# Last block of an attention + quantized FFN kernel: DMA transposes for tiles 8 to 13, FFNs moved later, a reordered tail

### What is the reference?

```python
x = x + attn(layernorm(x))        # (xn Q^T)(xn K^T)^T / 32, softmax over 4096 keys, times xn @ VO
h = layernorm(x)
a_scale = max(abs(h), axis=-1) + 1e-8
a = round(clip(h / a_scale * 127))                  # integers, exact in bf16
w_scale = mean(abs(W)) + 1e-8
w = clip(round(W / w_scale), -1, 1)
x = x + (a @ w^T) * (w_scale * a_scale / 127)
```

### What was edited?

Tiles 8 to 13 are transposed by the DMA as well, into one of two `aqT` buffers that alternate; TensorE transposes only tiles 14 and 15. Inside the last block a tile's FFN stands eight slots behind its V instead of six, and F12 leaves the block. The tail becomes V15, F12, first half of F13, T14, second half of F13, F14, T15, F15, where a half is 512 output columns. VectorE runs the chain of tile 14 to its scale ahead of tile 15's residual. Residual rows of tiles 10 to 15 (12 to 15 before) are loaded ahead into free space, one store earlier in the SP queue; transposes stand in the SP queue two tiles ahead of the store.

```diff
@@ -60,9 +60,6 @@
-TD = 8
 def st_share(n, slot):
     return share(NT, 16, 31, slot) if n == 0 else share(NT, 2, 31, slot)
@@ -73,8 +70,7 @@
 VO_SLOT = {(t // 4 + 1) * 32 + 8 * (t % 4) + 1: t for t in range(8)}
 VO_SLOT.update({97 + 4 * (t - 8): t for t in range(8, 14)})
 RS_SLOT = {k + (3 if t < 8 else 2): t for k, t in VO_SLOT.items()}
-AT_SLOT = {k + 4: t for k, t in VO_SLOT.items() if t >= TD}
-FF_SLOT = {k + (11 if t < 8 else 6): t for k, t in VO_SLOT.items() if t < 13}
+FF_SLOT = {k + (11 if t < 8 else 8): t for k, t in VO_SLOT.items() if t < 12}
 VC_SLOT = {120: (0, 1, 2), 121: (3,), 123: (4,), 125: (5,), 127: (6,)}
 LAST = 32 * NB
 WABS_SLOT = {8 + j // 2: (j - 1, j) for j in range(1, DC, 2)}
@@ -83,13 +79,14 @@
 WQ_SLOT = {16 + 2 * j: j for j in range(DC)}
-TL = NQ - 4
+TL = NQ - 6
 TC = NQ - 2
-TAIL = [("V", 15), ("F", 13), ("T", 14), ("F", 14), ("T", 15), ("F", 15)]
+TAIL = [("V", 15, None), ("F", 12, None), ("F", 13, 0), ("T", 14, None), ("F", 13, 1), ("F", 14, None),
+        ("T", 15, None), ("F", 15, 0), ("F", 15, 1)]
 PAIRS = [(k, "V", t, 4) for k, t in VO_SLOT.items()] + [(k, "F", t, 4 if t < 7 else 2) for k, t in FF_SLOT.items()]
 PAIRS = [x[1:] for x in sorted(PAIRS)]
-PAIRS += [("V", 14, 4), ("V", 15, 0), ("F", 13, 2), ("F", 14, 4), ("F", 15, 0)]
+PAIRS += [("V", 14, 4), ("V", 15, 0), ("F", 12, 2), ("F", 13, 4), ("F", 14, 2), ("F", 15, 0)]
 PAIR_OF = {(kind, t): b for kind, t, b in PAIRS}
@@ -127,7 +124,7 @@
         hx = [sb(f"hx{p}", [128, D]) for p in range(2)]
         hn = sb("hn", [128, D])
         aq = [sb(f"aq{p}", [128, D], BF16) for p in range(2)]
-        aqT = sb("aqT", [128, D], BF16)
+        aqT = [sb(f"aqT{p}", [128, D], BF16) for p in range(2)]
         KQT = sb("KQT", [128, DC * 128], BF16)
         ident = sb("ident", [128, 128], BF16)
         onesf = sb("onesf", [128, 128])
@@ -155,7 +152,7 @@
         PT0f = PT[0][:].bitcast(F32)
-        hxt = [PT0f[:, 1024 * r:1024 * (r + 1)] for r in range(4)]
+        hxt = [PT0f[:, 1024 * r:1024 * (r + 1)] for r in (0, 1, 2, 3, 6, 7)]
         hnt = [PT0f[:, 1024 * r:1024 * (r + 1)] for r in range(4, 6)]
         aTt = [OT[0][:, 1024 * r:1024 * (r + 1)] for r in range(2)]
@@ -163,7 +160,7 @@
             return hx[t % 2][:] if t < TL else hxt[t - TL]
         def aT_of(t):
-            return aqT[:] if t < TC else aTt[t - TC]
+            return aqT[t % 2][:] if t < TC else aTt[t - TC]
         pb = [es.enter_context(nc.psum_tensor(f"pb{k}", [128, 512], F32)) for k in range(8)]
         pbh = [p[:].bitcast(BF16) for p in pb]
@@ -173,7 +170,7 @@
         d_w = [sem(f"d_w{j}") for j in range(DC)]
         d_r = [sem(f"d_r{p}") for p in range(2)]
         d_o = [sem(f"d_o{p}") for p in range(2)]
-        d_t = [sem(f"d_t{r}") for r in range(4)]
+        d_t = [sem(f"d_t{r}") for r in range(6)]
         d_aT = [sem(f"d_aT{p}") for p in range(2)]
         a_hn, v_sc, g_round, a_aq = sem("a_hn"), sem("v_sc"), sem("g_round"), sem("a_aq")
         g_init, g_scaled, g_clip, g_xn = sem("g_init"), sem("g_scaled"), sem("g_clip"), sem("g_xn")
@@ -207,23 +204,28 @@
                 e.dma_start(out=hx[t % 2][:], in_=xb[128 * t:128 * (t + 1), :]).then_inc(d_r[t % 2], 16)
             def turn(t):
                 e.wait_ge(v_aq, t + 1)
-                if t:
-                    e.wait_ge(t_f, t)
-                e.dma_start_transpose(out=aqT[:].rearrange("p (c f) -> p c f", f=128),
+                if t >= 2:
+                    e.wait_ge(t_f, t - 1)
+                e.dma_start_transpose(out=aqT[t % 2][:].rearrange("p (c f) -> p c f", f=128),
                                       in_=aq[t % 2][:]).then_inc(d_aT[t % 2], 16)
             load(0)
             load(1)
             turn(0)
             for t in range(NQ):
-                if t + 1 < TD:
-                    turn(t + 1)
-                if t == 8:
+                if t == 7:
                     e.wait_ge(t_pv, 3 * DC)
                     e.wait_ge(g_sum, 3 * (NT - 1))
-                    for r in range(4):
+                    for r in range(6):
                         e.dma_start(out=hxt[r], in_=xb[128 * (TL + r):128 * (TL + r + 1), :]).then_inc(d_t[r], 16)
+                if t < 8:
+                    turn(t + 1)
+                elif t == 8:
+                    turn(9)
+                if 8 <= t < TC - 2:
+                    turn(t + 2)
                 if t == NQ - 1:
                     e.wait_ge(v_out, 2 * t + 1)
                     e.dma_start(out=y[128 * t:128 * (t + 1), 0:512], in_=hx_of(t)[:, 0:512]).then_inc(d_o[t % 2], 16)
@@ -413,10 +415,8 @@
                 own(e.tensor_scalar(out=hn[:], in0=hn[:], scalar1=s[:, 6:7], scalar2=MAGIC,
                                     op0=OP.mult, op1=OP.add))
                 settle()
-                if 2 <= t < TD + 2:
+                if t >= 2:
                     e.wait_ge(d_aT[p], 16 * (t // 2))
-                elif t >= TD + 2:
-                    e.wait_ge(t_aT, t - TD - 1)
                 e.tensor_scalar(out=aq[p][:], in0=hn[:], scalar1=MAGIC, scalar2=None,
                                 op0=OP.subtract).then_inc(v_aq, 1)
@@ -463,7 +463,7 @@
                 own(e.tensor_scalar(out=h, in0=h, scalar1=tst[:, 8 * t + 6:8 * t + 7], scalar2=MAGIC,
                                     op0=OP.mult, op1=OP.add))
                 settle()
-                e.wait_ge(t_aT, t - TD - 1)
+                e.wait_ge(d_aT[t % 2], 16 * (t // 2))
                 e.tensor_scalar(out=aq[t % 2][:], in0=h, scalar1=MAGIC, scalar2=None,
                                 op0=OP.subtract).then_inc(v_aq, 1)
@@ -505,12 +505,13 @@
                         out_rows(FF_SLOT[k])
             residual(14)
             stats(14)
+            back(14)
             residual(15)
-            back(14)
             stats(15)
-            out_rows(13)
+            out_rows(12)
             back(15)
             round_last()
+            out_rows(13)
             settle()
             out_rows(14)
             out_rows(15)
@@ -601,17 +602,13 @@
                 e.activation(out=s[:, 3:4], in_=s[:, 3:4], func=AF.Exp, scale=-0.5).then_inc(a_rstd2, 1)
             def evict_aT(t):
-                e.wait_ge(t_aT, t - TD + 1)
-                if t < TC:
-                    if t:
-                        e.wait_ge(t_f, t)
-                else:
-                    e.wait_ge(t_vo, TL)
+                e.wait_ge(t_aT, t - TC + 1)
+                e.wait_ge(t_vo, NQ - 4)
                 e.copy(out=aT_of(t), in_=pbh[6]).then_inc(a_aT, 1)
             def rounded():
                 e.wait_ge(g_round, 1)
-                e.wait_ge(t_aT, TC - TD - 1)
+                e.wait_ge(d_aT[TC % 2], 16 * (TC // 2))
                 e.activation(out=aq[TC % 2][:], in_=hnt[0], func=AF.Copy, bias=-MAGIC).then_inc(a_aq, 1)
             def centre(t):
@@ -641,14 +638,12 @@
                             weight_abs(j)
                     if k in RS_SLOT:
                         rstd2(RS_SLOT[k])
-                    if k in AT_SLOT and k < LAST:
-                        evict_aT(AT_SLOT[k])
             centre(14)
             rstd2(14)
             rounded()
+            evict_aT(14)
             centre(15)
             rstd2(15)
-            evict_aT(14)
             evict_aT(15)
         @block.tensor
@@ -770,36 +765,42 @@
                 if t == TC:
                     e.wait_ge(a_aq, 1)
                 else:
-                    e.wait_ge(v_aq, t + 1 if t < TC else t)
-                if t > TD:
-                    e.wait_ge(a_aT, t - TD)
+                    e.wait_ge(v_aq, t)
+                    e.wait_ge(a_aT, 1)
                 for j in range(DC):
                     last = e.transpose(pbh[6][:, 128 * j:128 * j + 128], aq[t % 2][:, 128 * j:128 * j + 128], ident[:])
                 last.then_inc(t_aT, 1)
+            def turned(t):
+                if t < TC:
+                    e.wait_ge(d_aT[t % 2], 16 * (t // 2 + 1))
+                else:
+                    e.wait_ge(a_aT, t - TC + 1)
             def ffn(t):
                 b = PAIR_OF["F", t]
-                if t < TD:
-                    e.wait_ge(d_aT[t % 2], 16 * (t // 2 + 1))
-                else:
-                    e.wait_ge(a_aT, t - TD + 1)
+                turned(t)
                 if t == 0:
                     e.wait_ge(a_wq, DC)
                 pair_free("F", t)
-                if t == NQ - 1:
-                    for oh in range(2):
-                        for j in range(DC):
-                            last = e.matmul(pb[b + oh][:], aT_of(t)[:, 128 * j:128 * j + 128],
-                                            wq[:, 1024 * j + 512 * oh:1024 * j + 512 * oh + 512],
-                                            start=(j == 0), stop=(j == DC - 1))
-                        last.then_inc(t_f, 1)
-                    return
                 for j in range(DC):
                     for oh in range(2):
                         last = e.matmul(pb[b + oh][:], aT_of(t)[:, 128 * j:128 * j + 128],
```

(18 more changed lines are left out.)

### What does the profiler show before the change?

One profiled execution on the slowest core, in us unless ns is written; L12 is line 12 of the kernel. 1 busy time (PEld: TensorE's weight loads), 2 busy tenths in 40 slices (PEclk: granted clock), 3 DMA queues, 4 the chain that ended last, 5 costly groups with the idle time before them and its releaser, 6 DMA issues.

```text
span 503.4 us, 8318 instructions; the slowest of 8 cores (497.5 to 503.4 us)
## 1 busy us (share of the span) xinstructions
PE 449.9 (89%) x2482; PEld 236.3 (47%) x2482; DVE 269.4 (54%) x500; ACT 189.5 (38%) x328; POOL 229.9 (46%) x170
## 2 busy tenths in 40 slices
PE   0368686699999999999999999999999999999966
PEld 0244343144444444444444444444466766667722
DVE  2769793467788771542606253342616344854182
ACT  0688897166735562423222132232220111111030
POOL 5898794178869888544343334454330000000000
PEclk9998788789999999999999999999999999999989
DMA  8988686920000000103031121303030622111012
GB/s 200 322 262 262 228 252 164 218 39 1 0 2 1 1 1 1 21 2 105 1 104 40 65 64 42 106 1 105 1 105 26 224 87 83 43 43 44 1 42 83
DMA packets 20186, 42.74 MB, mean 85 GB/s; under 512 B 9648, under 2 KB 9648, under 8 KB 20144
## 3 DMA queue, kind: packets, MB, share of 16 engines
q1 hardware_dynamic: 18960, 39.85, 24.8%
q0 software_dynamic: 1184, 2.36, 3.2%
HBM read 34.08 MB, written 8.39 MB: 84 GB/s over the span
## 4 chain that ended last, share of the span: by engine, by line
PE 86%; ACT 5%; issue 5%; DMA 2%; DVE 2%; POOLq 0%; SPq 0%; ACTq 0%; DVEq 0%
PE pb L706 33%; PE pb L717 11%; PE pb L751 10%; PE pb L799 10%; PE pb L698 6%; PE pb L679 5%; PE pb L670 4%; PE pb L661 3%; ACT PT L538 2%; DMA PT<-xb 2%; PE pb L792 1%; PE pb L777 1%; PE pb L763 1%; PE pb L730 1%; ACT xqT L545 0%
## 5 line engine op out<-in xcount | busy, mean ns | idle before, releaser
L706 PE MATMUL pb<-PT,xn 128*128 128x512 bf16 x768 | 195.8, 381 | 0.8 <-ACT PT L570 0.4
L272 POOL TENSOR_TENSOR ssum<-ssum,PT 128x512 f32<-128x512 f32 x120 | 138.6, 1155 | 98.1 <-ACT PT L570 89.2
L570 ACT ACTIVATE PT<-pb 128x512 bf16<-128x512 f32 x128 | 74.3, 598 | 143.0 <-PE pb L698 143.0
L706 PEld LDWEIGHTS pb<-PT,xn 128*128 128x128 bf16 x768 | 75.0, 98 | 93.3 <-issue 10.0
L320 DVE TENSOR_REDUCE pmax<-pb 128x1 f32<-128x512 f32 x128 | 85.5, 689 | 30.2 <-PE pb L679 29.8
L390 DVE SCALAR_TENSOR_TENSOR hx<-pb,rinv,hx 128x512 f32<-128x512 f32 x24 | 16.9, 746 | 99.4 <-PE pb L751 78.7
L717 PE MATMUL pb<-PT,xn 128*128 128x256 bf16 x512 | 59.0, 273 | 0.0
L661 PE MATMUL pb<-ident,xn 128*128 128x128 bf16 x256 | 24.6, 256 | 36.0 <-ACT xn L530 18.8
L751 PE MATMUL pb<-VOc,OT 128*128 128x512 bf16 x240 | 54.3, 379 | 0.0
L717 PEld LDWEIGHTS pb<-PT,xn 128*128 128x128 bf16 x512 | 49.9, 98 | 8.2
L257 POOL TENSOR_SCALAR xn<-PT,mv,rstd 128x1024 bf16<-128x1024 f32 x13 | 49.1, 3781 | 9.7 <-ACT rstd L526 9.7
(11 more groups left out here) (88 smaller groups left out, 356.1 us busy)
## 6 DMA issues: line engine op xcount, KB each, us to landing
PT<-xb SPq DMA_DIRECT2D x30, 512.0 KB, 6.7
hx<-xb SPq DMA_DIRECT2D x18, 512.0 KB, 4.2
y<-hx SPq DMA_DIRECT2D x12, 512.0 KB, 3.0
PT<-wt SPq DMA_DIRECT2D x8, 512.0 KB, 5.6
VOc<-vo POOLq DMA_DIRECT2D x1, 2048.0 KB, 24.0
y<-PT SPq DMA_DIRECT2D x3, 512.0 KB, 2.8
y<-PT SPq DMA_DIRECT2D x2, 256.0 KB, 2.0
KQT<-kq POOLq DMA_DIRECT2D x1, 256.0 KB, 9.7
```

Of the source, the lines that this page charges most:

```text
L272: e.tensor_tensor(out=acc, in0=first, in1=PT[n % 2][:, 512 * kb:512 * kb + 512], op=OP.add).then_inc(g_sum, 1)
L570: e.activation(out=PT[n % 2][:, 512 * kb:512 * kb + 512], in_=pb[2 + kb % 2][:], func=AF.Exp).then_inc(a_exp, 1)
L706: last = e.matmul(pb[c % 2][:], xn[:, 1024 * kb + 128 * c:1024 * kb + 128 * c + 128], PT[n % 2][:, 512 * kb:512 * kb + 512], start=(kb == ...
```

### What were the times without the change?

| what | value |
|---|---|
| median of 3 runs (lowest to highest) | 505.58 us (505.33 to 506.03) |
| profiled execution, time | 504.89 us |
| its span, slowest core (8 cores: 497.5 to 503.4) | 503.4 us |
| PE busy | 449.9 us, 89% |
| DVE busy | 269.4 us, 54% |
| ACT busy | 189.5 us, 38% |
| GpSimd (POOL) busy | 229.9 us, 46% |
| PE share of the chain that ended last | 86% |
| PE in 40 equal slices, busy tenths | 0368686699999999999999999999999999999966 |
| granted TensorE clock in 40 slices, tenths | 9998788789999999999999999999999999999989 |

### Faster or slower?

The edit saved 1.2% of the run time.

| what | before | after |
|---|---|---|
| median time | 505.45 us (4 runs, 505.0 to 506.03) | 499.17 us (4 runs, 498.2 to 500.33) |
| ratio after to before | | 0.988, 95% interval 0.9859 to 0.9901 |
| profiled span, slowest core | 503.4 us (core 6) | 497.6 us (core 4) |
| PE busy | 449.9 us, 89% | 447.1 us, 90% |

The new median is 6.3 us lower, inside the predicted range of 494.6 to 500.5 us.

A forecast was written before the change was run, and what follows sets the result against it. TensorE was taken to bound the last block, and the chains of tiles 14 and 15 the tail. Block 7.3 us plus tail 1.5 us, 8.8 us off 505.6, gave 496.8 us, 8 times in 10 within 494.6 to 500.5.

The forecast's parts named there:

- TensorE bounds the block, and the DMA's work is off the path: Last block: TensorE busy in every slice up to the tail; eight slots between V and F should cover chain and transpose.
- the way to a slower kernel by late transposes: Last block: queued DMA transposes come late, TensorE waits some 2 us at six FFNs, its clock falls; 507 us, chance 0.05.
- The block would be 7.3 us shorter: Last block: six TensorE transposes removed, about 3.7 us, and F12 moved out, 3.62 us; V14 ends about 7.3 us earlier.
- The tail's order up to the transposes of tile 15 (T15): Tail: 9.05 us of work covers tile 14's chain of about 9.1; F14 ends 15.4 us after V14, T15 at 16.7.
- The 0.6 us taken off tile 14's chain: Tail: moving VectorE's work ahead brings tile 14's rounded rows from 9.7 to about 9.1 us after its V.
- the 16.4 and 16.7 us: Tail, after V14: tile 15's rows at 16.4 us, with tile 14's copy ahead of its centring, and T15 at 16.7.
- From T15's start to the end 9.0 us as before: End of the tail: 9.0 us from T15's start, as before, puts the end at 25.7 us after V14.
- the tail's forecast gain of 1.5 us: Tail: the end comes 25.7 us after V14, where it was 27.2; 1.5 us off.
- The sum: Whole kernel: 7.3 us from the block plus 1.5 from the tail, 8.8 us off 505.6, giving 496.8 us.

### Why was the prediction right in kind, with a gain 2.5 us too large?

The forecast was 8.8 us off, to 496.8 us; measured were 6.3 us, to 499.2 us. The main cause of the measured 6.3 us is that TensorE, which set the pace of the last block, has less to issue there: six groups of eight transposes went to the DMA, and the FFN of tile 12 (F12) went into waits of the tail. From the block's first matmul to the last chunk of tile 14's VO projection (V14) it took 104.99 us before, on cores without another wait, and 98.86 us after; what follows to the end is called the tail. The two parts were measured apart, with plain DMA copies in the place of the DMA transposes, which leave the 98.86 us as they are: with the six groups taken off TensorE and the old tail kept the kernel took 502.8 us and the block 102.8 us; with F12 moved and the new tail, but TensorE transposing as before, 501.3 us and 101.7 to 102.2 us.

- **TensorE bounds the block, and the DMA's work is off the path: right.** No FFN that reads a DMA's rows had TensorE waiting (idle 0.0 us on the slowest core, 98.86 us for the block on all eight), and the way to a slower kernel by late transposes did not occur. Its 507 us was not worked out: six waits of 2 us and two FFNs 2 us longer add 16 us to 496.8, which is 512.8, unless the tail hides part of them.
- **The block would be 7.3 us shorter: mis-sized, 6.13 us on cores without another wait.** The step added durations, 0.61 us for each transpose group and 3.62 us for F12. In a stream of matmuls the next group starts 0.45 us and 3.45 us after the start of these, so the room they take is 6 x 0.45 + 3.45 = 6.15 us. The Trainium skill, page "TensorE: Matmul & The Clock Gate", tells the two apart: "Single matmul latency" gives (398 + N) / 2.4 ns, 379 ns for 512 columns, and "Back-to-back issue gap" N / 2.4 + 2.5 ns, 216 ns, which it calls the isolated gap. The trace agrees with both, at 379 ns mean and 3.45 / 16 = 0.216 us. The same section's sustained spacing, 81 ns at 128 columns and 131 ns at 512, is not what the trace shows (0.45 / 8 = 0.056 us and 0.216 us); the measurement decides.
- **The tail's order up to the transposes of tile 15 (T15): right to some tenths.** After V14 ended (470.72 us), tile 14's rounded rows were due at 9.1 us and came at 9.2. The work ahead of tile 14's transposes, again added up from durations, was put at 9.05 us and was done by 8.6, so 0.7 us of TensorE's wait stayed where none was expected. Tile 14's FFN (F14) was due to end at 15.4 and ended at 15.1, in 3.62 us where it took 5.59 at a granted clock of 0.50; tile 15's rows were due at 16.4 and came at 16.2, and T15, due at 16.7, began at 16.4. The 0.6 us taken off tile 14's chain and the 16.4 and 16.7 us were put down without working, so their closeness is in part luck.
- **From T15's start to the end 9.0 us as before: this step failed on five of eight cores, the slowest among them.** There it took 497.6 - 487.15 = 10.45 us, the FFN of tile 15 (F15) taking 5.23 us in the place of 3.61, with the granted clock at 0.50 of full speed, the 1.2 GHz level. On the core that ended first it took 492.6 - 483.68 = 8.9 us. The forecast carried the old figure over, in which F15 ran in 3.61 us; but waits of 0.71, 1.31 and 1.41 us were left in the new order, the 1.31 us at a place, ahead of T15, that had none before. With these filled by matmuls whose result nobody reads, F15 took 3.61 us and the tail 25.9 to 26.1 us on all eight cores. So the tail's forecast gain of 1.5 us came on three cores (27.6 to 26.0 us), and the fallen clock took nearly all of it, or more, on the others: from slowest core to slowest core 27.76 to 27.47 us. The Trainium skill, page "TensorE: Matmul & The Clock Gate", section "What's actually happening", says that a block of the hardware sets the clock by how busy TensorE has recently been; the filled tail, in which F15 was fast on all eight cores, agrees with that.
- **The sum.** In place of 7.3 + 1.5 = 8.8 us, the slowest profiled cores show 105.33 - 98.86 = 6.5 us in the block and 27.76 - 27.47 = 0.3 us in the tail, less 371.27 - 370.31 = 1.0 us by which the later of them starts the block: 5.8 us of span, beside 6.3 us of median time. The 6.5 us holds 0.34 us of a wait that four of the eight cores did not have. Both errors of the sum point the same way, so none hides another.

What stays open is the worth of the tail's clock in the median time: the tails of single cores differ by about 1.5 us with a fast and a slow F15, but the times with and without the filled waits (ratios to the kernel before of 0.9840 and 0.9855) overlap. That the filled waits keep the clock up rests on more than one execution: mean clocks of a core that went only with a slow F15 (0.961, 0.962 and 0.978) stand at 17 of 32 cores in four executions of the changed kernel and at none of 32 in four of the filled one.

### What carries over to other kernels?

Size the removal of matmuls from a saturated stretch by the distance from start to start of the groups, not by their durations: groups overlapped by 0.17 us here, which made seven groups of 6.15 us look like 7.3 us. A short wait in such a stretch costs its length and the overlap that it breaks. Independent work at the end of a kernel is best put where the engine waits on the last tiles' chains; here F12 left the saturated block at 3.45 us, and where the clock stayed up the tail with F12 in it was 1.6 us shorter than before. When waits in a tail are shortened, look at every core's clock behind those that are left: a gain can be there on some cores and missing on the slowest.

### What did the hardware show that was not expected?

With the same order and the same waits of 1.31 and 1.41 us, F15 took 3.61 us on three cores and 5.15 to 5.30 us on five of one execution. So waits this short can lower the clock for the last FFN, but do not always do it; what decides it between the cores is not shown. Fifteen extra matmuls in the three waits kept it up on all eight cores, and delayed nothing: F15 began 19.05 us after the last chunk of V14 with them and without.
